# Attention sweep: one 896-column exponential a step, value sums in spare columns of the score banks

**Profiler page.** The page is one execution under the profiler, slowest core; times in us unless marked ns, Lnnn a source line. Parts: engine busy times, 40 slices in busy tenths (PEclk is TensorE's granted clock), DMA queues, the critical chain, the costliest instruction groups (busy, mean ns, idle before and its releaser), DMA issues. The chain is left out here.

```text
span 4752.7 us, 155422 instructions
## 1 busy us (share of the span) xinstructions
PE 4574.4 (96%) x53771; PEld 2006.1 (42%) x53771; DVE 4048.7 (85%) x7024; ACT 3897.0 (82%) x6715; POOL 3681.2 (77%) x3920
## 2 busy tenths in 40 slices
PE   7999999999999999999999999999999999888999
PEld 5666653333333333333333333333333333334655
DVE  6778888999999999999999999999999999774333
ACT  3555558999999999999999999999999999983121
POOL 5777777889888888888898989889888989762000
PEclk9999998999999999999999999999999999998999
DMA  3555651111111111111111111111111111342000
GB/s 99 153 159 161 176 148 47 31 34 34 33 31 35 31 34 32 34 35 30 33 35 35 31 34 33 34 31 35 34 31 33 34 35 30 129 165 89 0 37 8
DMA packets 222815, 269.11 MB, mean 57 GB/s; under 512 B 34366, under 2 KB 202809, under 8 KB 221289
## 3 DMA queue, kind: packets, MB, share of 16 engines
q1 hardware_dynamic: 167529, 203.57, 15.5%
q10 hardware_dynamic: 54528, 55.60, 3.9%
HBM read 174.57 MB, written 82.97 MB: 54 GB/s over the span
## 5 line engine op out<-in xcount | busy, mean ns | idle before, releaser
L1563 ACT ACTIVATE e_home<-ps_sweep,sk 125x448 f32<-125x448 f32 x6144 | 3439.8, 639 | 124.7 <-ACTq L1562 93.4
L1596 DVE TENSOR_REDUCE unit_max<-ps_sweep 128x1 f32<-128x500 f32 x5040 | 3002.9, 670 | 150.3 <-DVEq L1595 102.0
L1791 POOL TENSOR_SCALAR r<-e_home 125x896 f32<-125x896 f32 x2976 | 2776.4, 951 | 434.6 <-ACT e_home L1563 279.6
L1351 PE MATMUL ps_av<-e_home,zt 126*17 126x224 f32 x24576 | 1705.0, 353 | 0.0
L1296 PE MATMUL ps_sweep<-q,k_home 54*128 54x448 bf16 x5760 | 1659.9, 356 | 0.0
L1327 PE MATMUL ps_sweep<-k_home,q 48*128 48x500 bf16 x5040 | 1590.4, 377 | 40.3 <-PEq L1326 29.2
L1346 PE MATMUL ps_av<-r,vt 125*16 125x224 f16 x12288 | 851.8, 267 | 32.4 <-PEq L1337 11.7
L1327 PEld LDWEIGHTS ps_sweep<-k_home,q 48*128 48x128 bf16 x5040 | 370.1, 93 | 1183.4 <-issue 1150.1
L1346 PEld LDWEIGHTS ps_av<-r,vt 125*16 125x16 f16 x12288 | 299.1, 85 | 879.6 <-issue 879.4
L1351 PEld LDWEIGHTS ps_av<-e_home,zt 126*17 126x17 f32 x24576 | 626.5, 96 | 0.4
L1296 PEld LDWEIGHTS ps_sweep<-q,k_home 54*128 54x128 bf16 x5760 | 522.0, 93 | 64.6 <-issue 16.2
(11 more groups left out here) (269 smaller groups left out, 2918.1 us busy)
## 6 DMA issues: line engine op xcount, KB each, us to landing
k_rows<-krows ACTq DMA_DIRECT2D x48, 1000.0 KB, 7.2
k_home<-k_rows SPq DMA_DIRECT2D x408, 93.8 KB
k_home<-k_rows SPq DMA_DIRECT2D x120, 281.2 KB
e_home<-in_ctxT SPq DMA_DIRECT2D x48, 500.0 KB, 4.4
vr<-v_raw SPq DMA_DIRECT2D x128, 187.5 KB
cb<-in_ctxT SPq DMA_DIRECT2D x16, 1500.0 KB, 6.1
v_raw<-e_home SPq DMA_DIRECT2D x12, 1000.0 KB
v_raw<-vb SPq DMA_DIRECT2D x12, 1000.0 KB
```

Of the source, the lines that this page charges most:

```text
L1351: last = pe.matmul(psav[c:c + WIDE, lo:hi], zt[u][0:ONES_ROW + 1, i + s, :], e[(i + s) % SLOTS][0:ONES_ROW + 1, g, lo:hi], start=False, st ...
L1563: act.activation(e[i % SLOTS][0:KT, g, :], score_bank(i, g, both)[0:KT, 0:HALF], ACT.Exp, scale=sk[u][:, i:i + 1]).then_inc(e_wrote[h % 2], 1)
L1596: top = dve.tensor_reduce(unit_max[:, b, j * NPIECE + at:j * NPIECE + at + 1], ps[:, 0:SB], axis=AX.X, op=ALU.max)
L1791: pool.tensor_scalar(r[i % SLOTS][:, :, :], e[i % SLOTS][0:KT, :, :], 1.0, HALFWORD, ALU.mult, ALU.add)\
```

**Starting point.**

| what | value |
|---|---|
| time, median of 3 (lowest, highest) | 4755.86 us (4749.62, 4758.78) |
| the profiled execution's own time | 4754.47 us |
| its span | 4752.7 us |
| TensorE matmul busy | 4574.4 us, 96% |
| VectorE busy | 4048.7 us, 85% |
| ScalarE busy | 3897.0 us, 82% |
| GpSimd busy | 3681.2 us, 77% |
| mean granted TensorE clock | 0.986 |

**Reference program.**

```python
q = _fq_sym(q, axis=-1); k = _fq_sym(k, axis=-1); v = _fq_sym(v, axis=2)
attn = jnp.einsum('bhqd,bhkd->bhqk', q, k)
attn = jax.nn.softmax(attn.astype(jnp.float32), axis=-1)
attn = _fq_unsigned(attn, axis=-1)      # round(p / (max(p)/255)) * (max(p)/255)
out = jnp.einsum('bhqk,bhkd->bhqd', attn, v)
```

**Change tried.**

- The two scores of a step go to the first 448 columns of two neighbouring banks, and one exponential reads both (896 columns). Four banks now serve the scores, in two pairs; one semaphore value tells a whole tile.
- Three banks instead of four serve the pieces. The sums' bank is the fourth bank of that tensor.
- The value sums are made in the last 64 columns of the two score banks of a step, in three parts per chunk, and ScalarE copies them into `zt` ahead of that step's exponential. The copies and the waits for them are gone from VectorE.
- VectorE no longer waits for its own last maximum of a chunk: `k1_free` is raised once the first piece of the next chunk is ready.
- The order in TensorE's step: wait for the exponential two tiles back, (value sums), first score, a piece if there are two, second score, a piece, then the sums.
- Pieces stay at 500 columns; the cuts come from a list. The first head's maximum reads only the columns that were written.
- In the last pass, one projection matmul group moves behind the folding of the last head.

```diff
-        ps1 = [psA[:, i, :] for i in range(4)]
+        ps1 = [psA[:, i, :] for i in range(3)]
+        psav = psA[:, 3, :]
-        ps2 = [psum(st, f"ps_sweep2_{i}", [P, BANK]) for i in range(3)]
-        psav = psum(st, "ps_av", [P, BANK])
+        ps2 = psum(st, "ps_scores", [P, 4, BANK])
...
+    SUMMED, SUMMED_FIRST = (19, 20, 21), (1, 2, 3)
+    VTILES_SUMMED = CT // len(SUMMED)
+        def score_banks(i):
+            lo = i % 2 * 2
+            return ps2[:, lo:lo + 2, 0:HALF]
+        def spare_columns(i):
+            lo = i % 2 * 2
+            return ps2[3 * QUAD:, lo:lo + 2, HALF:]
...
             def score(i, g, u, y):
-                pe.matmul(score_bank(i, g, False)[:, 0:HALF], k2[u][:, i * KT:i * KT + P],
-                          q2[y][:, g * HALF:(g + 1) * HALF], start=True, stop=True,
-                          tile_position=(0, 0)).then_inc(s2_ready, 1)
+                made = pe.matmul(score_banks(i)[:, g, :], k2[u][:, i * KT:i * KT + P],
+                                 q2[y][:, g * HALF:(g + 1) * HALF], start=True, stop=True, tile_position=(0, 0))
+                if g == 1:
+                    made.then_inc(s2_ready, 1)
...
+            def sum_values(i, u, part):
+                if part == 0:
+                    pe.wait_ge(vt_ready, 2).then_inc(vt_ready, -2)
                 flat = vt[u][:, :, :].rearrange("p t d -> p (t d)")
-                ps = turn.next()
-                pe.wait_ge(s1_free, 1).then_inc(s1_free, -1)
-                pe.matmul(ps[3 * QUAD:, 0:VCOLS], less[:, :], flat[:, half * VCOLS:(half + 1) * VCOLS],
-                          start=True, stop=True, tile_position=(0, 3 * QUAD)).then_inc(vs_ready, 1)
+                cols = VTILES_SUMMED * HDIM // 2
+                for g in range(2):
+                    lo = (2 * part + g) * cols
+                    pe.matmul(spare_columns(i)[:, g, 0:cols], less[:, :], flat[:, lo:lo + cols],
+                              start=True, stop=True, tile_position=(0, 3 * QUAD))
...
-                for g in range(2):
-                    ready = pair_ready if both and g == 1 else s2_ready
-                    act.wait_ge(ready, 1).then_inc(ready, -1)
-                    act.activation(e[i % SLOTS][0:KT, g, :], score_bank(i, g, both)[0:KT, 0:HALF], ACT.Exp,
-                                   scale=sk[u][:, i:i + 1]).then_inc(e_wrote[h % 2], 1)
+                act.wait_ge(s2_ready, 1).then_inc(s2_ready, -1)
+                if summed is not None:
+                    own, part = summed
+                    lo, hi = part * VTILES_SUMMED, (part + 1) * VTILES_SUMMED
+                    act.activation(zt[u if own else 1 - u][3 * QUAD:, lo:hi, 0:HDIM].rearrange("p (b t) d -> p b t d", b=2),
+                                   spare_columns(i).rearrange("p b (t d) -> p b t d", d=HDIM), ACT.Copy)
+                act.activation(e[i % SLOTS][0:KT, :, :], score_banks(i)[0:KT, :, :], ACT.Exp,
+                               scale=sk[u][:, i:i + 1]).then_inc(e_wrote[h % 2], 1)
...
             def piece(n, y):
+                if n % UNITS == 0 and n > 0:
+                    dve.sem_inc(k1_free[1 - j % 2], 1)
-                if n % UNITS < UNITS - 1:
+                if n < SCORES - 1:
                     top.then_inc(s1_free, 1)
                 else:
                     dve_done(top)
```

TensorE's step with both sweeps:

```diff
+                        if second and (i >= 2 or not head_start or finished is not None):
+                            if i >= 2:
+                                exponentials(i - 2, u, 1 - y, last)
...
+                        if second:
+                            score(i, 0, u, 1 - y)
                         for ahead, n in todo[:-1]:
                             piece(n, 1 - y if ahead else y)
-                        for g in range(2):
-                            if second:
...
-                                score(i, g, u, 1 - y)
-                            if g == 0:
-                                step_sums(i, u, head_start)
...
-                                for ahead, n in todo[-1:]:
-                                    piece(n, 1 - y if ahead else y)
+                        if second:
+                            score(i, 1, u, 1 - y)
+                        for ahead, n in todo[-1:]:
+                            piece(n, 1 - y if ahead else y)
+                        step_sums(i, u, head_start)
```

More of the change, by code:

```diff
@@ L31 @@
 NPIECE = CK // SB
+CUTS = [a * SB for a in range(NPIECE)] + [CK]
 SLOTS = 8
@@ L292, in load_first_chunk, with head_max @@
         load_first(1, 1, 1)
-    def head_max(h1):
-        dve_done(dve.tensor_reduce(run_max[:, :], unit_max[:, :, :], axis=AX.X, op=ALU.max))
+    def head_max(h1, columns=NCH * NPIECE):
+        dve_done(dve.tensor_reduce(run_max[:, :], unit_max[:, :, 0:columns], axis=AX.X, op=ALU.max))
         dve_done(dve.tensor_tensor(shift[:, :], run_max[:, :],
@@ L814, in dve_program @@
             dve.wait_ge(sq_landed, 16).then_inc(sq_landed, -16)
-            head_max(0)
+            head_max(0, NGEN)
             high_part()
@@ L1068, in build @@
     stage(keys_and_values)
-    psA = psum(ctx, "ps_sweep1", [P, 4, BANK])
+    psA = psum(ctx, "ps_maxima", [P, 4, BANK])
     LAST = (HEADS - 1) % (P // HDIM) * HDIM
@@ L1145, in __init__ @@
             def __init__(self):
-                self.used, self.banks = 0, 4
+                self.used = 0
             def next(self):
                 self.used += 1
-                return ps1[self.used % self.banks]
+                return ps1[self.used % len(ps1)]
         def pieces(step, ahead, more):
@@ L1163, in pieces, with summed_at @@
             return [(True, n) for n in range(lo, lo + EARLY[step - MAIN])] if more else []
[L1165 to L1173, removed]
+        def summed_at(j, i, first, second, finished, last):
+            if second and finished is None and j == 0 and i in SUMMED_FIRST:
+                return True, SUMMED_FIRST.index(i)
+            if i in SUMMED and second and (first or not last):
+                return False, SUMMED.index(i)
+            return None
+        def score_banks(i):
[4 more added lines that the diff above has]
+            return ps2[3 * QUAD:, lo:lo + 2, HALF:]
         def over_chunks(chunk):
@@ L1283, in pe_program, with exponentials @@
             turn, written = Turn(), itertools.count()
-            def exponentials(i, g, u, y, last):
+            def exponentials(i, u, y, last, pair=None):
                 n = next(written)
-                pe.wait_ge(e_wrote[n // PER_HEAD % 2], n % PER_HEAD + 1)
-                if g == 1 and i == CT - 1:
+                pe.wait_ge(e_wrote[n // STEPS % 2], n % STEPS + 1)
+                if i == CT - 1:
                     pe.sem_inc(k2_free[u], 1)
@@ L1292, in exponentials @@
                         pe.sem_inc(q2_free[y], 1)
+                    if pair is not None:
+                        pe.sem_inc(k1_free[u], 1)
+                        if last:
+                            pe.sem_inc(q1_free[pair], 1)
             def score(i, g, u, y):
-                pe.matmul(score_bank(i, g, False)[:, 0:HALF], k2[u][:, i * KT:i * KT + P],
-                          q2[y][:, g * HALF:(g + 1) * HALF], start=True, stop=True,
-                          tile_position=(0, 0)).then_inc(s2_ready, 1)
[L1300 to L1306, removed]
+                made = pe.matmul(score_banks(i)[:, g, :], k2[u][:, i * KT:i * KT + P],
+                                 q2[y][:, g * HALF:(g + 1) * HALF], start=True, stop=True, tile_position=(0, 0))
+                if g == 1:
+                    made.then_inc(s2_ready, 1)
             def score_pair(i, u, y):
                 rows = slice(ROWS1, ROWS1 + MROWS)
[L1311 to L1314, removed]
+                pe.matmul(score_banks(i)[:, 0, :], k2[u][:, i * KT:i * KT + P], q2[1 - y][:, 0:HALF],
+                          start=True, stop=True, tile_position=(0, 0))
+                pe.matmul(score_banks(i)[:, 1, :], k1[u][rows, i * KT:i * KT + P], q1[y][rows, HALF:],
+                          start=True, stop=True, tile_position=(ROWS1, 0)).then_inc(s2_ready, 1)
             def piece(n, y):
@@ L1326, in piece @@
                 pe.wait_ge(s1_free, 1).then_inc(s1_free, -1)
-                pe.matmul(ps[:, 0:SB], q1[y][rows, b * QB:(b + 1) * QB], k1[u][rows, at * SB:(at + 1) * SB],
+                pe.matmul(ps[:, 0:CUTS[at + 1] - CUTS[at]], q1[y][rows, b * QB:(b + 1) * QB], k1[u][rows, CUTS[at]:CUTS[at + 1]],
                           start=True, stop=True, tile_position=(ROWS1, 0)).then_inc(s1_ready, 1)
@@ L1381, in shift_rows @@
                     last.then_inc(shift_turned, 1)
-            def sum_values(u, half):
-                pe.wait_ge(vt_ready, 1).then_inc(vt_ready, -1)
+            def sum_values(i, u, part):
+                if part == 0:
+                    pe.wait_ge(vt_ready, 2).then_inc(vt_ready, -2)
                 flat = vt[u][:, :, :].rearrange("p t d -> p (t d)")
-                ps = turn.next()
```

(96 more changed lines are left out.)

6 lines of the change are left out of this document (removed).

**Estimate beforehand.** ScalarE was taken to bound most steps, with GpSimd close behind; 170 us from ordinary steps and 25 from the last pass, less 15 for stalls, gave 4,756 - 180 = 4,576 us, range 4,490 to 4,680.

**Outcome.** About level: a run takes 0.46% less time than it did.

The changed kernel takes 4734.35 us (median of 4 executions, 4731.6 to 4735.17) against 4757.01 us; the ratio is 0.9954, with a 95% interval of 0.9940 to 0.9968. That is 22.7 us less where 181 were forecast, and it lies outside the range of 4,490 to 4,680 us. The profiled execution has a span of 4732.6 us.

What follows compares the result with a forecast made beforehand.

Steps and rivals of the forecast that it cites:

- The step that failed is the first: In most of the span, ScalarE's two exponentials take 1.124 us a pair and end each step last.
- The forecast of 170 us: Over 2,880 steps outside the last pass, a step of 1.10 us, 0.06 less, saves 170 us.
- The cost of the new exponential, 0.935 us: On ScalarE, one exponential of 896 columns costs 0.562 + 0.373 us, from exponential spacing and timed PSUM copies.
- The loss of a maxima bank: On TensorE, three maxima banks for four leave little to spare; no time was given for it.
- The term that did bring time: VectorE, needing 1.036 us a step for maxima, loses value-sum copies of 68.1 us in 2,600 us, 0.03 a step.
- The forecast that GpSimd would be next: After ScalarE, GpSimd's own need of 1.084 us a step comes next, its extra work coming in bursts.
- The last pass, where 25 us were forecast: There, without pieces, ScalarE's pair falls from 1.124 to about 0.97 us over 192 steps, saving 25 us.
- The strongest way to the other side: Two pairs of score banks tie exponential, sums, scores and hand-over into 2.36 us per two steps, giving about 4,820 us.

**Why the prediction was wrong.**

The main cause: TensorE, not ScalarE, set the ordinary step, so a shorter exponential shortened nothing there. In the kernel before, its steps last 1.07 us with one piece of maxima and 1.11 us with two. With exponentials cut from 448 to 352 columns the kernel before took 4751 us instead of 4755, 0.1% less. What the change did bring in passes 2 to 15 is a balance of two other things: the ordinary steps (1 to 14 of the 24 of a chunk) lost 44 us to a missing bank for maxima, and the steps around the value sums gained 56 us.

The step that failed is the first, that two exponentials take 1.124 us and end the step last. That number was read from 18 exponentials in one unbroken stretch of 10.12 us. The stretch shows the rate at which work was fed, not the engine's own rate. The durations of neighbouring exponentials (639 ns) overlap, and the union of overlapping durations hides gaps: at one start every 0.56 us the engine looks fully busy. That it can start one sooner stands in the same trace (start, length, count at the end):

```profile
2352.12 1.16 ACT L1563 ACTIVATE e_home<-ps_sweep,sk 125x448 f32<-125x448 f32 x2
```

Two exponentials of 0.64 us in 1.16 us started 0.52 us apart. In the last pass, where TensorE has no pieces to make, 52 in a row from 4132.26 us on take 27.41 us. By the prediction's own way of counting that is 27.41 / 52 = 0.527 us an exponential, against 10.12 / 18 = 0.562. More than half of all exponentials in that trace followed their predecessor by 0.50 to 0.54 us. ScalarE's pair thus needs no more than 1.05 us. Nor did TensorE wait for it: between 1200 and 3800 us of the kernel before, an exponential ended 20 waits ahead of scores, 5.6 us in all:

```profile
PEld ps_sweep L1296 <- ACT e_home L1563: 5.6, 20, 0.4
```

With the matmuls of rounded words left out of TensorE, the ordinary step of the kernel before fell from 1.111 to 1.050 us (medians; the means are 1.122 and 1.081). The forecast of 170 us hung on 1.124.

The cost of the new exponential, 0.935 us, was close. When nothing holds them, exponentials of 896 columns follow each other by 0.88 to 0.92 us, and one lasts 1.007 us. So ScalarE became free by some 0.15 us a step, as its idle time shows, and in the ordinary steps hardly anything had waited for it. Most of TensorE's waits for an exponential in the changed kernel (341 of 384 in the passes with both sweeps) stand in steps 22, 23 and 0, right behind the copies on ScalarE. The Trainium skill, "Perfetto Trace Analysis", section "Optimizing Scalar/DVE Operations", says that grouping into larger operations can improve throughput if the engine is saturated. The traces agree with the condition: ScalarE's busy time fell by 286 us and the time by 23.

The loss of a maxima bank was named (TensorE "has little to spare either") and put at nothing. It was the largest single cost. With three banks for four and nothing else changed, the kernel before took 4912 us, 156 us more; 44 us of them lie in the ordinary steps, 70 in the steps around the value sums, which take two of the three banks there, and 28 in the steps that end a pass. Two pieces keep VectorE busy for 2 x 0.585 = 1.17 us and TensorE's step is 1.11 us; 3 of 4 steps have two pieces. Over the mix VectorE has time enough, but a run of two-piece steps must be carried by banks. Four carried it: 9% of the pieces waited for a bank. Three do not: 30% waited, and steps 1 to 14 of a chunk went from 1.122 to 1.150 us, 44 us over 1,526 of them. With maxima over 384 columns, and so a faster VectorE, the changed kernel's ordinary steps fell back to 1.121 us and its time by 62 us to 4672 us. The Trainium skill, "PSUM — Partial Sum Buffer", section "Specifications (TRN2)", lists eight banks per partition; the change spends four on scores, three on maxima and one on the sums, so one more pair bank for scores is one less for maxima.

The term that did bring time was worth one clause in the prediction: that VectorE loses the value-sum copies, 0.03 us a step. With the value sums put back into the maxima banks and on VectorE, the changed kernel took 4821 us, 86 us more. A step with a value sum lasted 1.31 us on average before (1.147 without one), two such steps a chunk, and 1.18 us after (1.150 without), three a chunk. In such a step of the kernel before, TensorE gives 0.25 us to the sum's matmul and then waits 0.22 us for a bank, while VectorE still has the copy of 0.36 us ahead; how the 86 us divide among the matmul, the bank and the copy was not tried. With three banks the old value sums cost more than with four: the steps around them took 1.243 us with them put back, 1.216 in the kernel before and 1.160 in the changed one.

With two exponentials of 448 columns a step put back in the changed kernel, it took 4801 us, 66 us more, 47 of them in the stretch of each chunk where three value-sum copies (0.27 us each) come in three successive steps, and 2 in the ordinary steps. So the large exponential pays for moving the copies to ScalarE; it did not shorten the ordinary step. Taken together: a bank less, +156 us; value sums moved, -86; one exponential, -66; that is +4, and -23 were measured. The terms were measured beside different neighbours and need not add up: the 156 us hold the value sums' wait for banks, which went with their move. What the other 27 us are beyond such an overlap (the new order on TensorE, the wait dropped behind each chunk) was not tried.

The forecast that GpSimd would be next, at 1.084 us a step, was not put to the test by the change, as the step stayed above it. The run without the matmuls of rounded words supports it in part: its ordinary steps gained 0.06 us (0.04 in the mean), to less than 1.084, and the kernel only 0.5%. TensorE's wait for rounded words, from GpSimd, grew there from 7 to 45 us in the 2,600 us between 1200 and 3800, and that for a maxima bank from 20 to 40. The last pass, where 25 us were forecast (0.154 us on 192 steps is 30), gave 4.7: its steps took 1.20 us before and 1.175 after, not 1.124 and 0.97. TensorE's idle time ended by an exponential fell there only from 76 to 49 us; what else set these steps was not tried. The strongest way to the other side, a ring of exponential and scores at 1.18 us a step, was not what made the steps long: with two pieces 967 of 2,214 steps took about 1.17 us (1.155 to 1.185), but only 251 did with a faster VectorE and the ring left as it is, and the kernel before, which has no pairs of score banks, got a mean of 1.150 us by three banks alone.

**What to carry to other kernels.**

An engine that looks full in a merged stretch may be fed at exactly that rate by another: when three engines show the same period, look for the shortest spacing that each reaches in the same trace; one whose spacing falls below the period elsewhere need not be what sets it, and shortening its work alone is the test. Count a buffer that a change takes from a producer and its consumer as a cost of its own, even where the consumer's average is below the period; bursts decide. An operation that shares a rotation of buffers also holds one while it stands in the consumer's queue; count that beside its own duration.

**What was not expected of the hardware.**

Exponentials out of PSUM overlap by 0.11 us: 448 columns last 639 ns and follow each other every 0.52 to 0.53 us when nothing holds them, 896 columns last 1,007 ns and follow every 0.89 us. A maximum of 500 columns lasts 0.67 us and follows every 0.585 us, one of 384 columns 0.554 and 0.474 us. On TensorE the first piece beside the two scores of a step costs nothing (its usual step is 1.07 us with one piece, and where there is none it is seldom shorter), as the trace shows them at the same time and the kernel puts them in different rows of the array, and a second costs 0.04 us.
